# A graph network on one NeuronCore: spreading the indices of empty slots, and handling selectors four at a time in two attention passes

## The chip, the cores and the metric

The kernel runs on one core of one Trainium2 chip. The metric is the device time of one execution in microseconds (us); smaller is better. All tensors are float32.

## The reference, cut to what matters

A graph of 3125 nodes with 256 features and 50000 edges (src, dst, edge_weight) goes through four residual layers. Each normalises x, takes a relu, and adds the output of a graph layer. What every layer has at its heart is a gather of rows by edge and a sum over edges:

```python
x = x + L0(h)   # sum over dst of edges into src: adj_val * (h @ W)[dst]
x = x + L1(h)   # two graph convolutions, 256 and 512 wide, with gelu
x = x + L2(h)   # two graph convolutions with edge weights
# L3, attention:
z = (h @ W_s.T)[src] + (h @ W_t.T)[dst]
e = leaky_relu(z, 0.2) @ W_attn.T
alpha = exp(e - max over src) / (sum of it over src)
x = x + segment_sum(h[src] * alpha[:, None], dst) @ W_fc.T + b_fc
```

## The kernel before, in words

**Slots.** The 3125 nodes are 25 tiles of 125. The edges are sorted into slots by the tile of their destination, and once more by the tile of their source. A chunk is 128 slots of one tile; there are 416 chunks, 26 turns of a loop over 16 (GROUP). 50000 edges fill some 404 chunks in part or whole; the slots left over, 3248 of 53248, are padding, and the last 12 or so chunks hold nothing else. The index of a padded slot is 0 (`src_idx`, `dst_idx`), and its local node number is -1 (`src_loc`, `dst_loc`), so that it matches no node. The sorting by destination is unpacked on DVE in `unpack_targets` (lines 1280 to 1294), the sorting by source in the setup block (lines 676 to 690).

**Gathers.** For each chunk GpSimd issues an indirect DMA (line 891) that reads 128 rows of a table in HBM, one to a partition, into one of 16 buffers in `G`. Its 128 indices come from `stage`, into which ACT (line 863) or DVE (line 871) copies them a quarter, four chunks, at a time. A quarter may be staged when the chunks that used its buffers before are done. So GpSimd's queue waits for staging once in four gathers.

**Seven passes** gather: five are `sum_over_edges` (tables 0 to 4), in which a chunk's rows are multiplied by a selector (a 128x125 matrix of zeros and ones built on DVE from the local numbers, lines 903 and 905) on PE (line 954), and the sum is added on DVE to the rows of the chunk's tile (lines 988 and 990). The last two are the attention's, and their steps are written out by hand: `run_steps` calls, for every engine, `step(it, r)` for each chunk r of turn it, and a step names chunks ahead and behind by fixed offsets.

**Scoring pass** (table_pt, chunks by source). Per chunk: DVE builds the selectors of four chunks in one operation (`build_four`, line 1480); PE turns each (`turn`, line 1485) into bank 4 or 5; ACT copies it into SBUF (`copy_turned`, line 1491 or 1494), into one of four places; PE expands the own rows of the tile with it and adds the gathered rows (`expand`, lines 1500 and 1503, banks 0 to 3); DVE takes the score (`take_score`, line 1519); ACT makes a grid of it (line 1594), PE turns that (line 1570, banks 6 and 7), DVE takes the maximum over four chunks (line 1635) and ACT the exponentials (line 1602). Before line 1500 PE waits for the copy, the gather (`arrived`) and the score of the chunk four before.

**Weighing pass** (table_src, chunks by destination). The same up to the score; in even chunks DVE adds the gathered rows (line 1510) instead of PE. ACT then makes the weight (lines 1775 and 1781) and scales the rows (line 1786), PE multiplies by the selector (`multiply`, line 1756) into bank 6 or 7 in turn, and DVE adds the sum to x (`add`, line 1805). DVE's step r is: build the selectors of chunks r+8 to r+11 (if r is a multiple of 4), add the gathered rows of r, score r-1, add the sum of r-5, stage the indices of r+8 to r+11 (if r is a multiple of 4). PE's step r is: expand r+1, turn r+3, multiply r-4, which waits for the addition of r-6.

**Tile numbers.** PE and DVE read the tile of each chunk into a register (`tile_of`, line 910): a load and some register steps of their sequencers. The value that a wait compares with is worked out by a register step too, where no register holds it yet; such steps stand under the line of the wait.

## Time and profile before

| | before |
|---|---|
| median of 3 runs | 5005.49 us (5005.48 to 5007.48) |
| the profiled execution | 5002.66 us |
| its span, first to last instruction | 5000.9 us |
| PE busy | 4271.1 us (85%) |
| DVE busy | 3294.6 us (66%) |
| ACT busy | 1575.8 us (32%) |
| GpSimd (POOL) busy | 3120.6 us (62%) |
| moved by DMA | 536.40 MB, mean 107 GB/s |
| mean granted clock of PE | 0.881 of full speed |

Engines: PE is the matmul engine, PEld its weight loads, DVE the vector engine, ACT the scalar engine, POOL is GpSimd, and a q behind a name is that engine's sequencer, which waits, branches and computes registers. "L891" is line 891 of the kernel. An arrow `out<-in` names what an operation writes and reads; behind it stand the shapes. In brackets or behind a bar stands the idle time of the engine just before, and what ended it; "issue" is time in which nothing that the profile shows was waited for.

### The profile page before, as it was taken

To read this page: it belongs to the slowest core of one execution; us is meant where nothing else is said; L and a number is where in the kernel's file an instruction comes from. 1 tells how busy PE (TensorE), PEld (TensorE's weight loads), DVE (VectorE), ACT (ScalarE), POOL (GpSimd) and SP (SyncE) were. 2 spreads that over 40 slices of the span, in tenths; PEclk is the share of its full clock that TensorE was granted. 3 is DMA by queue.
4 is the path that set the end of the run, shared out by engine and by line. 5 is a ranking of instruction groups with operands and counts; after the bars stand their busy time and mean duration, and the time that the engine had idled before them with its cause. 6 is when DMAs were issued, how large, how long until landed. Compare 5 with 4: busy or idle time off the path is not lost. (4 is left out here: it accounts for less than half of the span.)

```text
span 5000.9 us, 95009 instructions
## 1 busy us (share of the span) xinstructions
PE 4271.1 (85%) x14285; PEld 2476.0 (50%) x14286; DVE 3294.6 (66%) x9212; ACT 1575.8 (32%) x5824; POOL 3120.6 (62%) x3147
## 2 busy tenths in 40 slices
PE   2999899948999988888978988789788999799996
PEld 1666555525555422222553334333347777576765
DVE  5676888867888657775345555566535666477775
ACT  5533222222222200000220001000026777566664
POOL 2884677736777447774037775677727777366664
PEclk9999999979999999999975566555679999899998
DMA  2100333333333357774023334333324333366665
GB/s 79 28 2 8 94 99 99 99 65 98 99 95 95 80 154 209 209 210 122 0 72 105 105 105 91 98 105 105 105 59 124 102 103 104 77 184 186 184 186 147
DMA packets 212830, 536.40 MB, mean 107 GB/s; under 512 B 57349, under 2 KB 88287, under 8 KB 212758
## 3 DMA queue, kind: packets, MB, share of 16 engines
q0 software_dynamic: 173600, 492.91, 36.4%
q1 hardware_dynamic: 35338, 41.28, 2.6%
q10 hardware_dynamic: 3820, 1.43, 0.1%
q8 instruction: 23, 0.38, 0.0%
q14 instruction: 49, 0.40, 0.0%
HBM read 501.79 MB, written 33.38 MB: 107 GB/s over the span
## 5 line engine op out<-in xcount | busy, mean ns | idle before, releaser
L891 POOL DMA_INDIRECT G<-table,stage x2080 | 2012.4, 968 | 1204.4 <-issue 662.7
L954 PE MATMUL bank<-G,sel 128*125 128x256 f32 (+2 forms) x4160 | 1847.2, 539 | 270.4 <-DMA G<-table,stage 155.2
L954 PEld LDWEIGHTS bank<-G,sel 128*125 128x125 f32 x4160 | 826.9, 228 | 1371.6 <-issue 495.6
L988 DVE TENSOR_TENSOR acc<-bank,acc 125x257 f32 (+2 forms) x1248 | 641.0, 514 | 459.4 <-PE bank L954 323.1
L1208 PE MATMUL bank<-G,acc 125*128 125x416 f32 x1600 | 719.1, 531 | 154.6 <-ACT acc L1244 83.2
L891 POOL DMA_INDIRECT G<-table_src,stage x416 | 402.4, 967 | 261.6 <-DVE stage L871 161.2
L863 ACT ACTIVATE stage<-src_idx 128x4 int32 (+1 forms) x416 | 82.6, 201 | 1505.8 <-PE bank L954 1466.8
L1244 ACT ACTIVATE acc<-acc,G 125x128 f32<-125x128 f32 x800 | 281.7, 392 | 782.9 <-DVE acc L1218 774.1
L891 POOL DMA_INDIRECT G<-table_pt,stage x416 | 406.4, 977 | 129.3 <-issue 127.1
L1208 PEld LDWEIGHTS bank<-G,acc 125*128 125x128 f32 x1600 | 270.0, 189 | 299.8 <-issue 179.1
L1519 DVE SCALAR_TENSOR_TENSOR G<-bank,wa_b 128x258 f32<-128x258 f32 x624 | 264.0, 423 | 206.6 <-PE bank L1503 198.4
L591 POOL DMA_INDIRECT records_s<-acc x225 | 297.5, 1322 | 149.1 <-issue 149.1
L1503 PE MATMUL bank<-G,ident 128*128 128x258 f32 x1248 | 376.4, 382 | 0.0
L1226 DVE TENSOR_SCALAR G<-iota_n,G 125x416 f32<-125x416 f32 x800 | 370.1, 463 | 0.1
L990 DVE SCALAR_TENSOR_TENSOR x<-bank,small,x 125x256 f32 x416 | 201.2, 484 | 208.2 <-PE bank L954 122.6
L1500 PE MATMUL bank<-acc 125*128 x832 | 270.6, 407 | 41.7 <-ACT acc L1491 22.7
L1500 PE MATMUL bank<-hbuf,acc 125*128 x832 | 271.4, 408 | 38.0 <-ACT acc L1494 20.5
L905 DVE TENSOR_SCALAR sel<-iota_n,dst_loc,ew 128x125 f32<-128x125 f32 x832 | 291.9, 352 | 9.2 <-issue 8.3
L903 DVE TENSOR_SCALAR sel<-iota_n,dst_loc 128x125 f32<-128x125 f32 x832 | 245.7, 296 | 35.0 <-PEq L526 35.0
L1503 PEld LDWEIGHTS bank<-G,ident 128*128 128x128 f32 x1248 | 239.3, 192 | 35.2
L1756 PE MATMUL bank<-G,acc 128*125 128x256 f32 x832 | 253.7, 386 | 1.2 <-DVE x L1805 1.2
L1805 DVE TENSOR_TENSOR x<-bank,x 125x256 f32 x416 | 175.9, 423 | 100.2 <-PE bank L1756 60.7
(276 smaller groups left out, 5666.5 us busy)
## 6 DMA issues: line engine op xcount, KB each, us to landing
G<-table,stage POOLq DMA_INDIRECT x2080
G<-table_pt,stage POOLq DMA_INDIRECT x416
G<-table_src,stage POOLq DMA_INDIRECT x416
table<-acc SPq DMA_DIRECT2D x25, 250.0 KB
table<-acc SPq DMA_DIRECT2D x50, 125.0 KB
records_s<-acc POOLq DMA_INDIRECT x225, 2.7
table_pt<-hbuf SPq DMA_DIRECT2D x25, 126.0 KB
table_src<-acc SPq DMA_DIRECT2D x1, 3149.4 KB
```

The source lines that it names most:

```text
L591: pool.indirect_dma_start(records_s, bass.IndirectOffsetOnAxis(ap=adr_s[:, c:c + 1], axis=0), rec_in_s[:, c, :], None).then_inc(sent[h], 16)
L891: pool.indirect_dma_start(gathered(width, r), None, table, bass.IndirectOffsetOnAxis(ap=stage[:, r:r + 1], axis=0))\
L905: return nc.vector.tensor_scalar(sel[:, r % NSEL, :], iota_n[:, 0:P], col(local, c, 1, 128), col(weight, c, 1, 128), ALU.is_equal, ALU.mult)
L954: nc.tensor.matmul(bank[r % NPS][0:P, 0:width], sel[:, r % NSEL, :], gathered(width, r), start=True, stop=True).then_inc(summed, 1)
L988: nc.vector.tensor_tensor(row, summed_in, row, ALU.add).then_inc(added, 1)
L1208: nc.tensor.matmul(bank[into][:, 0:CHUNKS], aside_part[:, r % 8, :], aside_chunk[:, r % 4, :], start=isinstance(j, int) and j == 0, stop=i ...
L1226: nc.vector.tensor_scalar(aside_chunk[:, r % 4, :], iota_n[0:P, :], col(chunk_d, j), None, ALU.is_equal)\
L1244: nc.scalar.activation(aside_part[:, r % 8, :], aside_hot[:, r % 8, :], ACT.Copy, scale=col(values, j))\
L1500: last = nc.tensor.matmul(bank[r % NPS][:, 0:WPT], turned_sel[r % NPS], at(own_rows, tile, 0, WPT), start=True, stop=not on_pe)
L1503: last = nc.tensor.matmul(bank[r % NPS][:, 0:WPT], ident[:, :], gathered(width, r, 0, WPT), start=False, stop=True)
L1519: nc.vector.scalar_tensor_tensor(z, bank[r % NPS][:, 0:WPT] if on_pe else z, 0.0, wa_b[:, :], ALU.max, ALU.mult, accum_out=escore[:, c:c + ...
L1756: nc.tensor.matmul(bank[6 + r % 2][0:P, 0:D], own_sel[r % GROUP], gathered(WSRC, r, WPT, WPT + D), start=True, stop=True).then_inc(summed, 1)
```

## The change

Three things. First, the index of a padded slot becomes 24 times its partition number instead of 0, so that the padded slots of a chunk read 128 rows spread over the table. Second, both attention passes turn four selectors into one bank (4) and copy them with one ACT operation of 125x512; they use eight places for turned selectors, and the turn waits for the copy of the four before. Third, in the weighing pass the sums rotate over banks 5, 6 and 7 (bank 6 for the last chunk of a turn), the addition comes one step later, `build_four` moves to steps 2, 6, 10 and 14 for the chunks r+6 to r+9, and staging moves to steps 1, 5, 9 and 13 (LEAD 7) ahead of the addition. The last two moves are made in the scoring pass as well, where ACT stages.

```diff
         cols = sb("cols", [128, 24])
+        spare_row = sb("spare_row", [128, 1])
...
         put_part = flat[0:P, 6000:6000 + 2 * PUTS * SLOTS].rearrange("p (k a b) -> p k a b", k=2, a=PUTS)
-        unpacked = aflat[:, 0:CHUNKS]
+        unpacked, spare = aflat[:, 0:CHUNKS], aflat[:, CHUNKS:2 * CHUNKS]
         rec_pad = flat[:, 6000:6000 + CHUNKS * REC].rearrange("p (c k) -> p c k", k=REC)
...
                                allow_small_or_imprecise_dtypes=True).then_inc(const_ready, 1)
+                nc.gpsimd.iota(spare_row[:, :], [[1, 1]], base=0, channel_multiplier=NODES // SLOTS,
+                               allow_small_or_imprecise_dtypes=True)
                 nc.gpsimd.memset(ones[:, :], 1.0).then_inc(const_ready, 1)
...
                 dve.wait_ge(rec_s_loaded, 16)
-                nc.vector.tensor_tensor(dst_idx[:, :], unpacked, rec_s[:, :, 0], ALU.add)
+                nc.vector.tensor_tensor(unpacked, unpacked, rec_s[:, :, 0], ALU.add).then_inc(unpack_own, 1)
                 dve.wait_ge(unpack_own, 4)
-                nc.vector.tensor_tensor(src_loc[:, :], src_loc[:, :], rec_s[:, :, 1], ALU.add)
+                nc.vector.tensor_tensor(src_loc[:, :], src_loc[:, :], rec_s[:, :, 1], ALU.add).then_inc(unpack_own, 1)
                 nc.vector.tensor_tensor(ew_s[:, :], bank[4][:, 0:CHUNKS], rec_s[:, :, 2], ALU.add)
+                dve.wait_ge(unpack_own, 6)
+                nc.vector.tensor_scalar(spare, src_loc[:, :], -1.0, spare_row[:, :], ALU.is_equal, ALU.mult).then_inc(unpack_own, 1)
+                dve.wait_ge(unpack_own, 7)
+                nc.vector.tensor_tensor(dst_idx[:, :], unpacked, spare, ALU.add)
...
             @block.tensor
             def _(pe):
...
         def unpack_targets(dve):
...
             records = bank[6][:, 0:CHUNKS]
-            spot = flat[:, 6000:6000 + CHUNKS]
+            spot, free = flat[:, 6000:6000 + CHUNKS], flat[:, 6000 + CHUNKS:6000 + 2 * CHUNKS]
             nc.vector.tensor_scalar(spot, records, 1.0 / SLOTS, 0.5 / SLOTS - 0.5, ALU.mult, ALU.add).then_inc(unpack_own, 1)
-            dve.wait_ge(unpack_own, 5)
+            dve.wait_ge(unpack_own, 8)
             nc.vector.tensor_scalar(spot, spot, ROUND, None, ALU.add).then_inc(unpack_own, 1)
-            dve.wait_ge(unpack_own, 6)
+            dve.wait_ge(unpack_own, 9)
             nc.vector.tensor_scalar(spot, spot, ROUND, None, ALU.subtract).then_inc(unpack_own, 1)
-            dve.wait_ge(unpack_own, 7)
-            nc.vector.tensor_copy(src_idx[:, :], spot)
+            dve.wait_ge(unpack_own, 10)
             nc.vector.scalar_tensor_tensor(dst_loc[:, :], spot, -float(SLOTS), records, ALU.mult, ALU.add)\
                 .then_inc(unpack_own, 1)
-            dve.wait_ge(unpack_own, 8)
+            dve.wait_ge(unpack_own, 11)
+            nc.vector.tensor_scalar(free, dst_loc[:, :], 0.0, spare_row[:, :], ALU.is_equal, ALU.mult).then_inc(unpack_own, 1)
             nc.vector.tensor_scalar(dst_loc[:, :], dst_loc[:, :], -1.0, None, ALU.add)
+            dve.wait_ge(unpack_own, 12)
+            nc.vector.tensor_tensor(src_idx[:, :], spot, free, ALU.add)
...
         def keep_weights(dve):
...
         WPT = D + 2
-        turned_sel = [acc[0:P, q, WPT:WPT + SLOTS] for q in range(NPS)]
+        QUAD = 4
+        first_turned = 2 * NPS + HALF
+        turned_sel = [acc[0:P, first_turned + q, WPT:WPT + SLOTS] for q in range(2 * QUAD)]
         a_built, a_turned, a_copied, expanded, zed, scored = (sem(f"att_{s}") for s in (
...
-        def turn(pe, it, r, before):
...
-            pe.wait_ge(a_built, it * GROUP + (before + r + 1))
-            nc.tensor.transpose(bank[4 + r % 2][0:P, 0:SLOTS], own_sel[r % GROUP], ident[:, :]).then_inc(a_turned, 1)
...
-        def copy_turned(act, it, r, before, flip):
-            act.wait_ge(a_turned, it * GROUP + (before + r + 1))
-            wait_if(act, expanded, it * GROUP + (before + r + 1 - NPS))
+        def turn_four(pe, it, r, before):
...
+            pe.wait_ge(a_built, it * GROUP + (before + r + QUAD))
+            wait_if(pe, a_copied, it * (GROUP // QUAD) + ((before + r) // QUAD))
+            for k in range(QUAD):
+                last = nc.tensor.transpose(bank[4][0:P, k * SLOTS:(k + 1) * SLOTS], own_sel[(r + k) % GROUP], ident[:, :])
+            last.then_inc(a_turned, 1)
...
+        def copy_four(act, it, r, before, flip):
...
+            quad = it * (GROUP // QUAD) + (before + r) // QUAD
+            act.wait_ge(a_turned, quad + 1)
+            wait_if(act, expanded, it * GROUP + (before + r - QUAD))
+            s = first_turned + r % (2 * QUAD)
+            out, in_ = acc[0:P, s:s + QUAD, WPT:WPT + SLOTS], bank[4][0:P, :].rearrange("p (a b) -> p a b", a=QUAD)
             if flip:
-                nc.scalar.activation(turned_sel[r % NPS], bank[4 + r % 2][0:P, 0:SLOTS], ACT.Identity,
-                                     bias=ones[0:P, 0:1], scale=-1.0).then_inc(a_copied, 1)
+                nc.scalar.activation(out, in_, ACT.Identity, bias=ones[0:P, 0:1], scale=-1.0).then_inc(a_copied, 1)
             else:
-                nc.scalar.activation(turned_sel[r % NPS], bank[4 + r % 2][0:P, 0:SLOTS], ACT.Copy).then_inc(a_copied, 1)
+                nc.scalar.activation(out, in_, ACT.Copy).then_inc(a_copied, 1)
...
         def expand(pe, own_rows, tile, it, r, uses, before, width, on_pe):
-            pe.wait_ge(a_copied, it * GROUP + (before + r + 1))
+            pe.wait_ge(a_copied, it * (GROUP // QUAD) + (before + r) // QUAD + 1)
             pe.wait_ge(arrived[r % GROUP], arrival(it, r, uses))
             wait_if(pe, scored, it * GROUP + (before + r + 1 - NPS))
-            last = nc.tensor.matmul(bank[r % NPS][:, 0:WPT], turned_sel[r % NPS], at(own_rows, tile, 0, WPT),
+            last = nc.tensor.matmul(bank[r % NPS][:, 0:WPT], turned_sel[r % (2 * QUAD)], at(own_rows, tile, 0, WPT),
                                     start=True, stop=not on_pe)
...
-        LEAD = 2 * QUARTER
+        LEAD = 2 * QUARTER - 1
...
         def is_ahead(it, r):
...
-            return r % QUARTER == 0 and not (isinstance(it, int) and it * GROUP + r < GROUP - LEAD)
...
-        QUAD = 4
+            return r % QUARTER == 1 and not (isinstance(it, int) and it * GROUP + r + LEAD < GROUP)
...
         o = flat.shape[1] - 4 * CHUNKS
...
                 def step(it, r):
...
                         expand(pe, acc, tile_of(pe, src_tile_i, it, r + 1), it, r + 1, uses1, 0, WPT, True)
-                    if valid(it, r + 3):
-                        turn(pe, it, r + 3, 0)
+                    if r % QUAD == 0 and valid(it, r + 4):
+                        turn_four(pe, it, r + 4, 0)
                     if valid(it, r - 4):
...
                 pe.wait_ge(rows_built, 5)
-                run_steps(pe, 3, 4, step)
+                run_steps(pe, 4, 4, step)
...
             @block.scalar
             def _(act):
...
                 def step(it, r):
-                    if valid(it, r + 2):
-                        copy_turned(act, it, r + 2, 0, True)
+                    if r % QUAD == 1 and valid(it, r + 3):
+                        copy_four(act, it, r + 3, 0, True)
                     if valid(it, r - 3):
...
                         exps(it, r - 7 - half, 2 * half + 1)
-                run_steps(act, 2, 9, step)
+                run_steps(act, 3, 9, step)
...
             @block.vector
             def _(dve):
                 def build(it, r):
-                    if r % 4 == 0:
-                        wait_if(dve, gridded, it * GROUP + (r + 4 - GROUP))
-                        build_four(src_loc, it, r, ALU.not_equal)
+                    wait_if(dve, gridded, it * GROUP + (r + QUAD - GROUP))
+                    build_four(src_loc, it, r, ALU.not_equal)
...
                 def score(it, r):
...
                         largest(it, r - 6)
-                    if valid(it, r + 8):
-                        build(it, r + 8)
+                    if r % QUAD == 2 and valid(it, r + 6):
+                        build(it, r + 6)
                     if last:
...
         WSRC = WPT + 1 + D
...
+        def sum_bank(r):
...
+            s = r % GROUP
+            return bank[5 + (1 if s == GROUP - 1 else s % 3)][0:P, 0:D]
...
         lowered, exped, weighed = (sem(f"weigh_{s}") for s in ("lowered", "exped", "weighed"))
...
             @block.tensor
             def _(pe):
                 def multiply(it, r):
+                    s = r % GROUP
+                    ago = 2 if s in (1, GROUP - 1) else 4 if s in (0, 2) else 3
                     pe.wait_ge(weighed, it * GROUP + (r + 1))
-                    wait_if(pe, added, it * GROUP + (before + r - 1))
-                    nc.tensor.matmul(bank[6 + r % 2][0:P, 0:D], own_sel[r % GROUP],
+                    wait_if(pe, added, it * GROUP + (before + r + 1 - ago))
+                    nc.tensor.matmul(sum_bank(r), own_sel[r % GROUP],
                                      gathered(WSRC, r, WPT, WPT + D), start=True, stop=True).then_inc(summed, 1)
...
                 def step(it, r):
...
                         expand(pe, hbuf, tile_of(pe, dst_tile_i, it, r + 1), it, r + 1, uses2, CHUNKS, WSRC, r % 2 == 0)
-                    if valid(it, r + 3):
-                        turn(pe, it, r + 3, CHUNKS)
+                    if r % QUAD == 0 and valid(it, r + 4):
+                        turn_four(pe, it, r + 4, CHUNKS)
                     if valid(it, r - 4):
...
                 pe.wait_ge(bias_added, spreads[0])
-                run_steps(pe, 3, 4, step)
+                run_steps(pe, 4, 4, step)
...
             @block.scalar
             def _(act):
...
                 def step(it, r):
...
                         lower(it, r - 2)
-                    if valid(it, r + 2):
-                        copy_turned(act, it, r + 2, CHUNKS, False)
+                    if r % QUAD == 1 and valid(it, r + 3):
+                        copy_four(act, it, r + 3, CHUNKS, False)
                     if valid(it, r - 2):
...
                         weigh(it, r - 3)
-                run_steps(act, 2, 3, step)
+                run_steps(act, 3, 3, step)
...
             @block.vector
             def _(dve):
...
                     row = at(x, tile, 0, D)
-                    nc.vector.tensor_tensor(row, bank[6 + r % 2][0:P, 0:D], row, ALU.add).then_inc(added, 1)
+                    nc.vector.tensor_tensor(row, sum_bank(r), row, ALU.add).then_inc(added, 1)
...
                 def step(it, r):
-                    if r % 4 == 0 and valid(it, r + 8):
-                        wait_if(dve, summed, it * GROUP + (before + r + 12 - GROUP))
-                        build_four(dst_loc, it, r + 8, ALU.is_equal)
                     if valid(it, r) and r % 2 == 0:
...
                         take_score(dve, WSRC, it, r - 1, CHUNKS, r % 2 == 0, r // 2 + 1)
-                    if valid(it, r - 5):
-                        add(it, r - 5, tile_of(dve, dst_tile_i, it, r - 5))
                     if is_ahead(it, r):
                         stage_quarter_on_vector(dve, src_idx, it, r + LEAD, summed, before)
+                    if r % QUAD == 2 and valid(it, r + 6):
+                        wait_if(dve, summed, it * GROUP + (before + r + 6 + QUAD - GROUP))
+                        build_four(dst_loc, it, r + 6, ALU.is_equal)
+                    if valid(it, r - 6):
+                        add(it, r - 6, tile_of(dve, dst_tile_i, it, r - 6))
                 for r in range(0, GROUP, QUARTER):
```

## Rows read from the trace of the kernel before

**Rows 1.** The table of stretches, the two attention passes; columns: stretch, length, each engine's busy us.

```profile
3756.30:4300.00 543.70, 499.59 (x2499) 423.76 (x2500) 322.09 (x1144) 402.89 (x1747) 406.43 (x416) 0.99 0.40 107
4364.40:4963.00 598.60, 552.60 (x2487) 416.27 (x2487) 460.42 (x1653) 397.50 (x1660) 402.39 (x416) 0.99 0.67 183
```

**Rows 2.** The table of stretches, table3 pass, body and end; last: PE clock, DMA share, GB/s.

```profile
3060.00:3075.00 15.00, 14.17 (x25) 5.93 (x24) 8.14 (x24) 0.62 (x3) 11.34 (x13) 0.50 0.36 105
3080.00:3089.00 9.00, 5.94 (x10) 2.47 (x10) 3.45 (x11) 0.00 (x0) 6.87 (x8) 0.50 0.93 77
```

**Rows 3.** The timeline: start us, length; table3's body, then ends of table2, table3, scoring.

```profile
3059.83 0.95 POOL L891 DMA_INDIRECT G<-table,stage  x1 [0.30 <-issue]
...
3062.64 0.49 PEld L954 LDWEIGHTS bank<-G,sel 128*125 128x125 f32 x2 [0.71 <-DVE sel L905]
...
2320.14 0.95 POOL L891 DMA_INDIRECT G<-table,stage  x1 [0.30 <-issue]
2327.79 2.34 PE L954 MATMUL bank<-G,sel 128*125 128x512 f32 x4 [0.47 <-DMA G<-table,stage]
...
3088.59 0.95 POOL L891 DMA_INDIRECT G<-table,stage  x1 [0.30 <-issue]
3096.07 2.51 PE L954 MATMUL bank<-G,sel 128*125 128x256 f32 x4 [0.63 <-DVE acc L988]
...
4290.26 0.94 POOL L891 DMA_INDIRECT G<-table_pt,stage  x1 [0.30 <-issue]
4299.49 0.60 PE L1503 MATMUL bank<-G,ident 128*128 128x258 f32 x2
```

**Rows 4.** Line 1484 in the middle of the weighing pass: count, duration, first and last start.

```profile
L1484 PEldq ALU_OP  x192: 32/32/32, 4578.4 to 4849.9; - x192
```

**Rows 5.** Groups of instructions of the scoring pass: busy us, mean ns, idle before.

```profile
L891 POOL DMA_INDIRECT G<-table_pt,stage x416 | 406.4, 977 | 129.3 <-issue 127.1 <-ACT stage L863 2.3
```

**Rows 6.** Waits of the weighing pass: us in total, times, longest.

```profile
POOL G L891 <- DVE stage L871: 161.2, 98, 73.2
...
PEld bank L1500 <- issue: 116.1, 240, 1.0
...
DVE acc L1480 <- PE bank L1756: 36.0, 99, 0.9
```

**Rows 7.** The chain through the middle of the weighing pass, by line.

```profile
by line: PE bank L1500 25.4%; PE bank L1756 19.1%; issue 13.7%; PE bank L1503 9.6%; ACT acc L1494 7.0%; DVEq L910 5.0%; PE bank L1485 4.8%; ACT G L1786 3.1%; DVE G L1510 3.0%; DVE G L1519 2.1%; ACT escore L1775 1.8%; ACT escore L1781 1.2%; 
```

**Rows 8.** Three register steps of PE's sequencer in one chunk of the weighing pass.

```profile
L1484 PEldq ALU_OP  x1: 32/32/32, 4606.8 to 4606.8; - x1
...
L63 PEldq ALU_OP  x1: 32/32/32, 4606.9 to 4606.9; - x1
...
L910 PEldq TENSOR_LOAD <-dst_tile_i x1: 302/302/302, 4607.1 to 4607.1; - x1
```

**Rows 9.** The timeline of PE in the weighing pass, starts of three expansions.

```profile
4609.73 0.70 PE L1500 MATMUL bank<-hbuf,acc 125*128 x2 [0.26 <-ACT acc L1494]
...
4611.24 0.60 PE L1500 MATMUL bank<-hbuf,acc 125*128 x2
...
4612.22 0.66 PE L1500 MATMUL bank<-hbuf,acc 125*128 x2
```

**Rows 10.** The timeline of the scoring pass, a long gather and what ran beside it.

```profile
4016.49 0.67 DVE L1480 TENSOR_TENSOR acc<-iota_n,src_loc 128x500 f32<-128x500 f32 x1
...
4016.63 1.35 POOL L891 DMA_INDIRECT G<-table_pt,stage  x1 [0.30 <-issue]
```

**Rows 11.** Groups of instructions, DVE's unpacking of the sorting by destination.

```profile
L1291 DVE SCALAR_TENSOR_TENSOR dst_loc<-G,bank 128x416 f32<-128x416 f32 x1 | 0.6, 579 | 0.0
...
L1286 DVE TENSOR_SCALAR G<-G 128x416 f32<-128x416 f32 x1 | 0.4, 377 | 0.0
```

**Rows 12.** Groups of instructions, two copies of ACT from a bank of 512.

```profile
L1491 ACT ACTIVATE acc<-bank,ones 125x128 f32<-125x128 f32 x416 | 155.7, 375 | 141.3 <-PE bank L1485 136.7
...
L1088 ACT ACTIVATE G<-bank 128x500 f32<-128x500 f32 (+1 forms) x50 | 23.2, 464 | 3.8 <-PE bank L1043 3.8
```

## The prediction

> **What bounds the kernel now.** I read the page first. The profiled execution took 5002.7 us (span 5000.9 and 1.8 around it), 2.8 under the median of 5005.5; the sum is made against 5002.7 and moved to the median by adding 2.8. Then I took the busy times pass by pass. Seven passes gather 416 chunks of 128 rows each; the change touches all seven through the table's indices, and two through their code. The two are the scoring pass (543.7 us) and the weighing pass (598.6 us) [rows 1].
>
> Next, the ends of the passes. In the body of the table3 pass the 16 DMA engines are busy 0.36 of the time at 105 GB/s; in its last 9 us they are busy 0.93 at only 77 GB/s [rows 2]. So a byte costs about 3.5 times as much there. The last chunks hold no edge: their 128 indices are all 0, and every descriptor reads the same table row. The consequence is seen by pairing, by count, each gather with its matmul. In the body the load of the selector starts 1.9 us after the gather's end (3060.8 to 3062.6), and with a matmul pair of 1.2 us the sum is done 3.1 us behind the gather. At the pass's end the last pair is done 9.0 us behind it (3089.5 to 3098.6) [rows 3]. Gathers are issued at the usual pace to the end, so these waits are the transfers'.
>
> Then the weighing pass. Its chunks go by at 271.5/191 = 1.42 us (first and last start of line 1484) [rows 4], while a gather costs GpSimd 0.98 + 0.31 = 1.29 us where it waits for nothing, as in the scoring pass [rows 5]. In the weighing pass GpSimd waits for the staging copy about 0.9 us in every fourth chunk: 161.2 us in 98 waits, 73.2 of it one wait at the start [rows 6]. So the gathers are ahead, and the consumer sets the pace. The chain through the middle of the pass is PE's matmuls, with 13.7% issue and 5% DVE's sequencer [rows 7]. Two things are in it. One is issue: the first weight load of an expansion waits 116.1 us in 240 times for PE's own sequencer [rows 6]; its register steps, 32 ns long but starting 0.1 us apart, and a read of the tile number of 0.3 us [rows 8] nearly fill a chunk. The other is a loop: DVE stands at build_four, 36.0 us in 99 waits, for a sum that PE has only just begun [rows 6]; then it builds 0.68 us, so its additions and the staging copy are late; and PE's next multiply needs the addition of two chunks before, because there are two banks. Expansions start 0.98 us apart where neither bites and 1.51 where one does [rows 9]. In one turn of 16 chunks PE's sequencer stands after a multiply in three of them, for some 0.55 us each; so I estimate 1.7 us of the turn's 22.8 us for the loop, near three times the difference of those two steps.
>
> The scoring pass runs at 20.5 us per 16 chunks. GpSimd there does 16 x (0.95 + 0.30) = 20.0, the usual gather [rows 3], plus 0.4 for one gather of 1.35 us in the 16 [rows 10], and never waits to speak of (2.3 us in the pass) [rows 5]. It is within 2% of GpSimd's own pace.
>
> **The change part by part.**
> (1) Spread indices. The first unpacking adds one operation on 128x416 and turns the sum into the index into a third step; the nearest rows are 0.38 and 0.58 us. The second unpacking drops a copy (0.38) and adds 0.38 + 0.58 [rows 11]. Both lie on the path. I take +1.0 and +0.7 us, bounds +1.0 and +2.5 together. The small iota on GpSimd lies under the loads at the start: 0, with its cover gone 0.5. In return the empty chunks arrive at the body's pace. Ends against the body's 3.1 us: table3 9.0 - 3.1 = 5.9; table2 9.0 - 3.9 (by the same pairing its matmul starts 2.8 us behind its gather) = 5.1; table0, table1 and table4, three that repeat the pattern, 6.9, 5.3 and 5.6; scoring 8.9 - 4.4 = 4.5, where the pipeline is deeper [rows 3]. Sum 33.3 us. The weighing pass is consumer bound to its end: 0. Bounds: 0 if 24 rows apart is no better than one row, 36 if scoring follows its gathers at 3.1.
>
> (2) Four selectors at once. In each four chunks PE's sequencer loses three register steps of line 1484 (0.3 us) and their waits. It gains a wait for the copy, and the wait of each expansion for its score loses the value that line 1484 had computed, so that a step of 0.1 us comes back in most chunks of the weighing pass. In scoring the tile index supplies that value. I set the weighing pass's balance at 0, bounds -0.05 and +0.04 us per chunk. On ACT four copies of 375 ns become one of about 464 (the row of 128x500) [rows 12], about 0.26 us per chunk less; ACT is 0.74 busy in scoring [rows 1], and PE there stands about 0.45 us per four chunks for ACT's exponentials, behind these copies. So scoring becomes GpSimd's: 20.0 to 20.5 us per 16 instead of 20.5, of which I take half, 26 x 0.23 = -6 us. Bounds -13 and +31 (rival D).
>
> (3) Three banks, addition a step later, build and staging moved. build_four now waits for a sum three steps old, staging stands before the addition, and a multiply needs the addition of three chunks before (two in two chunks of 16). What is late next is PE's sequencer: 22.8 - 1.7 = 21.1 us per 16. I add 0.2 for the two tight chunks, where DVE has five operations of about 0.4 us and the build ahead of the addition. 26 x (22.8 - 21.3) = -39 us. Bounds: 0 if the wait only moves, and -60 at GpSimd's 20.5 per 16. The staging copy comes one step later against the expansions; GpSimd has slack for it in the weighing pass (it waits now), and in scoring the lead of the gathers can shrink by that.
> The drains grow by one step each: +0.5 us.
>
> Sum: +1.7 - 33.3 - 6 - 39 + 0.5 = -76 us; 5002.7 - 76 = 4926.7, and 4929.5 on the median's scale. I give 4930.
>
> **The rivals.**
> B. The weighing pass keeps its pace: issue is 13.7% of its chain, and the register steps that come back (0.04) with a renewed wait of DVE eat the loop's 0.1 us. For it: DVE's sequencer does its own tile read per chunk. Against it: DVE's 36 us at build_four has nothing behind it. Gain 33 + 6 - 2: 4969.
> C. Rows 24 apart are as slow as one row. For it: no row here shows a strided gather; against it: random rows run at 105 GB/s with the same packets. Gain 39 + 6 - 2: 4963. The Trainium skill, "DMA: Bandwidth & Descriptors", section "Latency and other measured facts", has slow pitches only from 2 MiB on; no run here shows it.
> D. Slower: the comparison of build_four holds up a gather in every four chunks. A gather whose start falls into line 1480 takes 1.35 us instead of 0.95; this happens once in 16 chunks now [rows 10]. In scoring the consumer will be slaved to the gathers, so the phase stays; if it is the bad one, four of four are hit: 20.0 + 1.6 = 21.6 us per 16, 26 x 1.1 = +29. In the weighing pass it costs 26 x 0.5 over my 21.3. That decides against the change only if C holds too and the four copies stall PE besides: 76 us over 208 groups is 0.37 us per group, the point from which the kernel is slower; at 0.45 per group, 5022. The Trainium skill, "SBUF — State Buffer", section "SBUF: two separate sides", says that a DVE operation with two SBUF inputs and a GpSimd operation that reads SBUF exclude each other for a whole instruction. By that rule the trace's long gathers are explained, and build_four, which reads two SBUF tensors, can cost up to 0.6 us in each group.
> E. The sequencer is relieved more than I count, and weighing runs at GpSimd's 20.5: 4908.
>
> **How the numbers follow.** My forecast 0.60, E 0.13, B 0.12, C 0.08, D and other mishaps 0.07 (half of it slower). The range goes from 4903 (E with the scoring pass at its bound) to 4974 (B with 5 us less from the ends). A measurement here tells about 0.2%, 10 us, from no change. All cases but D lie beyond that: faster 0.93, same 0.03, slower 0.04.
>
> **What would show it.** The last pair of each table pass done 3 to 4 us after the last gather, DMA engines at 0.36 and not 0.93; POOL's waits for the staging copy below 50 us beyond the first, build_four not waiting for PE, the multiplies' step at 21.3 us per 16; 104 copies of 125x512 per pass near 0.47 us; scoring below 540 us. I am wrong if the ends stay at 9 us, if lines of the sequencer grow in the weighing pass, or if gathers longer than 1.3 us appear four times in 16.

## The result and the profile after

The changed kernel took 4975.4 us (median of 5 runs, 4972.4 to 4981.5) where the kernel before took 5005.5 us beside it: ratio 0.9944, 95% interval 0.9932 to 0.9956. It is faster by 28 us (22 to 34), where I had given 4930 and a gain of 75. The profiled execution took 4979.7 us, its span 4978.0.

**The ends of the passes** first. The timeline of table3's end (start us, length), answering to [rows 3]:

```profile
3079.29 0.95 POOL L898 DMA_INDIRECT G<-table,stage  x1 [0.30 <-issue]
3079.80 3.58 PE L961 MATMUL bank<-G,sel 128*125 128x256 f32 x6 [0.17 <-DMA G<-table,stage]
```

and of the scoring pass's end:

```profile
4272.02 0.94 POOL L898 DMA_INDIRECT G<-table_pt,stage  x1 [0.30 <-issue]
...
4275.58 0.60 PE L1520 MATMUL bank<-G,ident 128*128 128x258 f32 x2
```

The last pair is done 3.1 us behind its gather (3083.4 - 3080.2) instead of 9.0, and in scoring 3.2 instead of 8.9. The table of stretches for the last 10 us of table3 (last: clock, DMA share, GB/s), where before the share was 0.93 at 77 GB/s [rows 2]:

```profile
3073.00:3083.00 10.00, 8.52 (x16) 3.72 (x16) 4.30 (x12) 0.00 (x0) 5.67 (x6) 0.59 0.30 92
```

**The two attention passes** have not moved. The table of stretches, windows of the same kind as in [rows 1]:

```profile
3736.30:4280.00 543.70, 515.25 (x2504) 409.29 (x2504) 324.11 (x1150) 346.58 (x1452) 407.38 (x416) 0.99 0.38 107
4340.00:4939.00 599.00, 547.37 (x2487) 415.43 (x2487) 468.74 (x1652) 398.54 (x1346) 395.48 (x416) 0.99 0.67 183
```

ACT is 56 us less busy in scoring, and nothing comes of it. For the weighing pass's pace I take a register step that TensorE's sequencer makes once in a turn of 16 chunks (count, duration ns, first and last start):

```profile
L1514 PEldq FUSED_REGOPS  x13: 42/42/42, 4577.2 to 4851.0; - x13
```

273.8/12 = 22.82 us a turn, against 22.74 before (271.5/191 x 16 from [rows 4]) and 21.3 in my forecast. The waits of the middle of the pass (4575 to 4850; us, times, longest) say what has changed:

```profile
PEld bank L1517 <- issue: 50.6, 109, 1.1
...
POOL G L898 <- DVE stage L878: 45.9, 46, 1.6
...
DVE x L1828 <- PE bank L1779: 16.6, 48, 0.4
...
PEld bank L1779 <- DVE x L1828: 10.0, 12, 0.8
PE bank L1779 <- DVE x L1828: 5.1, 12, 0.4
```

build_four's wait for a sum [rows 6] is gone. New is the multiply, line 1779, standing for an addition, line 1828: 12 times in 12 turns, 0.8 us each. The timeline shows one:

```profile
4603.58 0.67 DVE L1491 TENSOR_TENSOR acc<-iota_n,dst_loc 128x500 f32<-128x500 f32 x1
...
4604.17 0.41 DVE L1828 TENSOR_TENSOR x<-bank,x 125x256 f32 x1
...
4604.50 0.42 DVE L1536 SCALAR_TENSOR_TENSOR G<-G,wa_b 128x258 f32<-128x258 f32 x1
...
4604.65 0.70 PE L1517 MATMUL bank<-hbuf,acc 125*128 x2
...
4605.28 0.42 DVE L1828 TENSOR_TENSOR x<-bank,x 125x256 f32 x1 [0.36 <-issue]
...
4605.76 0.29 PEld L1779 LDWEIGHTS bank<-G,acc 128*125 128x125 f32 x2 [0.82 <-DVE x L1828]
...
4606.80 0.19 PEld L1517 LDWEIGHTS bank<-hbuf,acc 125*128 125x128 f32 x1 [0.75 <-issue]
```

This is chunk 15 of a turn. It shares its bank with chunk 13, whose addition DVE makes in this very step, from 4605.28 to 4605.70; TensorE starts at 4605.76. Counting the multiplies of the pass shows that all of these stands are chunk 15's. The next expansion then starts 2.16 us after the last one (4604.65 to 4606.81). In run e18 below, where no multiply stands, the same two expansions start 1.19 us apart (4586.61 to 4587.80). I read the difference as the sequencer's, which could not run ahead while it stood.

### The profile page after: what moved, and what is told of

Its sections match the earlier page's. It is cut to its first block and busy times, and to the rows that moved or that the text cites. A ratio compares the mean times of both kernels' runs of the same rounds, so it can differ in the third digit from the quotient of the medians.

```text
span 4978.0 us, 93781 instructions
## 1 busy us (share of the span) xinstructions
PE 4320.2 (87%) x14285; PEld 2465.7 (50%) x14286; DVE 3297.1 (66%) x9215; ACT 1517.5 (30%) x5200; POOL 3112.3 (63%) x3148
## 3 DMA queue, kind: packets, MB, share of 16 engines
q10 hardware_dynamic: 3820, 1.43, 0.1%
## 5 line engine op out<-in xcount | busy, mean ns | idle before, releaser
L961 PE MATMUL bank<-G,sel 128*125 128x256 f32 (+2 forms) x4160 | 1882.9, 545 | 206.8 <-DMA G<-table,stage 99.4
L898 POOL DMA_INDIRECT G<-table_src,stage x416 | 395.5, 951 | 263.4 <-DVE stage L878 160.9
```

The lines of the kernel that those rows point to most:

```text
L898: pool.indirect_dma_start(gathered(width, r), None, table, bass.IndirectOffsetOnAxis(ap=stage[:, r:r + 1], axis=0))\
L961: nc.tensor.matmul(bank[r % NPS][0:P, 0:width], sel[:, r % NSEL, :], gathered(width, r), start=True, stop=True).then_inc(summed, 1)
```

## The experiments

18 kernels, each in 4 to 11 runs beside the kernel before; all ratios are to that one. "Weighing" and "scoring" are us per 16 chunks in the profiled execution. A difference of 1 us there is 26 us of time, 0.0052 of the ratio. The changed kernel has 22.82, 20.60 and 0.9944.

| run | weighing | scoring | ratio (95%) |
|---|---|---|---|
| e1 spread indices only | 22.67 | 20.47 | 0.9935 (0.9921 to 0.9948) |
| e2 shared values | 22.84 | 20.49 | 0.9953 (0.9940 to 0.9967) |
| e3 late multiply | 21.99 | 20.60 | 0.9902 (0.9886 to 0.9917) |
| e4 = e2 + e3 | 21.68 | 20.49 | 0.9879 (0.9864 to 0.9894) |
| e5 = e4, build behind add, step 3 | 23.31 | 20.51 | 0.9975 (0.9964 to 0.9985) |
| e6 = e4, build behind add, step 1 | 21.67 | 20.50 | 0.9891 (0.9876 to 0.9906) |
| e7 = e2, build behind add, step 3 | 22.56 | 20.52 | 0.9938 (0.9924 to 0.9951) |
| e8 node row in PSUM | 22.73 | 20.00 | 0.9930 (0.9916 to 0.9943) |
| e9 part 3 taken back in weighing | 22.13 | 20.61 | 0.9919 (0.9906 to 0.9931) |
| e10 two banks | 28.43 | 20.62 | 1.0236 (1.0223 to 1.0249) |
| e11 = e4, staging behind add | 20.84 | 20.51 | 0.9852 (0.9840 to 0.9865) |
| e12 = e4 + e8 | 21.67 | 20.00 | 0.9870 (0.9856 to 0.9884) |
| e13 = e9 + three banks | 21.83 | 20.56 | 0.9891 (0.9876 to 0.9906) |
| e14 staging behind add | 22.83 | 20.62 | 0.9958 (0.9945 to 0.9972) |
| e15 = e3 + e14 | 21.23 | 20.57 | 0.9876 (0.9861 to 0.9891) |
| e16 = e11 + e8 | 20.87 | 20.00 | 0.9830 (0.9817 to 0.9844) |
| e17 = e13, add one step later | 23.90 | 20.60 | 1.0001 (0.9992 to 1.0010) |
| e18 changed kernel, add at r - 5 | 21.53 | 20.59 | 0.9884 (0.9869 to 0.9899) |

### e1: the spread indices alone

The kernel before with `spare_row` and the two unpackings of the change, nothing else.

> The kernel before with the spread indices alone. Theory A (the ends give all that was gained, the two attention passes nothing): about 33 us less than before, 4972 us, ratio 0.9934, with pages of 2 to 4 us behind each last gather. Theory B (the four-at-once and three-bank parts are worth something, and the spread less than its shorter ends show): only 10 to 20 us less, 4985 to 4995 us. Theory C (the two parts cost time, which the spread hides): more than 36 us less, below 4969 us.

4970.8 us against 5001.7: 31 us less (26 to 40 by the ratio). My terms for this part, +1.7 and -33.3, make 31.6. So this one part gives the whole gain of the change, and the other two together give nothing (0.9944 against 0.9935, within both intervals).

### e2 to e4: the two suspects in the weighing pass

e2 counts the quad semaphores in chunks, so that waits find their values already in a register:

```
-            wait_if(pe, a_copied, it * (GROUP // QUAD) + ((before + r) // QUAD))
+            wait_if(pe, a_copied, it * GROUP + (before + r))
...
-            pe.wait_ge(a_copied, it * (GROUP // QUAD) + (before + r) // QUAD + 1)
+            pe.wait_ge(a_copied, it * GROUP + (before + r // QUAD * QUAD + QUAD))
```

(with increments of QUAD on a_turned and a_copied). e3 multiplies a step later:

```
-                    if valid(it, r - 4):
-                        multiply(it, r - 4)
+                    if valid(it, r - 5):
+                        multiply(it, r - 5)
```

> The changed kernel with the semaphores of the four-at-once transposes and copies counted in chunks again, so that TensorE's waits share their register values: 5 fewer sequencer steps in a turn of 16 chunks of the weighing pass, 4 fewer in the scoring pass, the same work. Theory A (TensorE's sequencer carries the weighing pass, and the values that are no longer shared cost it about 0.5 us a turn): weighing 22.3 us per 16 chunks, 13 us less than the changed kernel, 4962 us. Theory B (the late additions alone set the pace): 22.8 us per 16, no difference, 4975 us.

> The changed kernel with the multiplication of the weighing pass one step later (chunk r - 5 instead of r - 4), which gives the additions a whole step more before the bank is wanted again; instructions the same. Theory A (one stand of 0.95 us in each turn, at the second chunk that has the same bank as the one two before it): 21.9 us per 16, 25 us less than the changed kernel, 4951 us. Theory B (the additions are late everywhere, so that three banks bring the loop back in another place, and a later multiplication only moves staging and selector building): 22.6 to 23.2 us per 16, 4970 to 4985 us. Theory C (staging a step later holds the gathers): slower than the changed kernel, over 4980 us.

> Both edits together. Theory A: the savings add up, 21.3 to 21.5 us per 16 chunks in the weighing pass, 4937 to 4941 us. Theory B: no more than the better of the two alone, because another engine (GpSimd's gathers or VectorE) takes over at 21.9 us per 16 or above.

Theory A of e2 failed: 4978.3 us, five steps fewer bring nothing while TensorE stands for the addition anyway. e3 gave 21.99 and 4953.5 us, as its theory A had it, and with most of the stand out of the way the shared values were worth 0.31 us a turn (e4, 4940.2 us; I had expected 0.5). The five steps were free while the sequencer had a stand to wait out, and cost some 0.06 us each (0.31/5) once most of it was gone.

### e5 to e7: moving the selector building

In all three the block `if r % QUAD == 2: build_four(... r + 6 ...)` stands behind the addition: in step 3 for r + 5 (e5, e7) or in step 1 for r + 7 (e6).

> The kernel with shared values and late multiplication, and on VectorE the selector building of the weighing pass behind the addition of the step after (step 3 of 4 instead of ahead of the addition of step 2). The late multiplication left two stands of 0.5 and 0.4 us a turn, both for an addition. Theory A (they are the additions that stand behind the selector building): both go, 21.7 becomes 20.9 us per 16 chunks, 20 us less than that kernel, 4920 us. Theory B (VectorE's sequencer, which loads a tile number for each addition, makes them late wherever the building stands): 21.5 to 21.7 us per 16, 4936 to 4940 us. Theory C (selectors come too late for the transposes at the step behind): over 21.7 us per 16, slower than 4940 us.

> The same with the selector building behind the addition of step 1 of 4: it is done two steps earlier and the additions of steps 2 and 3 come after it. Theory A (what matters is how near the building stands ahead of the additions of chunks 13 and 15): between the two, 21.1 to 21.5 us per 16, as the scoring of step 2 starts late and the addition of step 3 has partly caught up. Theory B: as before, 21.7. Theory C (late selectors): cannot show here, the building is earlier.

> Shared values and the building behind the addition of step 3, the multiplication where the change has it. Theory A (the stand of 1.0 us a turn is there because the addition of chunk 13 comes behind the building): most of it goes, 22.85 becomes 21.9 to 22.2 us per 16, 4955 us. Theory B (the multiplication asks for chunk 13's addition too early whatever stands ahead of it): 22.6 to 22.9, 4972 to 4978 us.

e5 went the way of its theory C. The waits of its middle (4575 to 4850) have TensorE's transposes standing for the selectors once a turn, which e4 does not show:

```profile
PEld bank L1498 <- DVE acc L1491: 4.8, 12, 0.4
```

These stands are 0.4 us a turn of the 1.6 that e5 lost. For the rest the trace names no other engine: ahead of the first weight load of the expansions it has 69.0 us of issue, where e4 has 48.5.

e6 changed nothing: building is not what makes the additions of e4 late. e7 took 0.28 us a turn off e2, not 0.7 or more, and the stand stayed, once a turn and as long as in the changed kernel:

```profile
PEld bank L1778 <- DVE x L1827: 10.4, 13, 0.8
```

So the place of build_four was not its cause: what stays is the order of steps, in which chunk 15 asks for an addition of its own step.

### e9 and e10: part 3 taken back, and the tight condition everywhere

e9 leaves the four-at-once part and takes back banks, addition, building and staging in the weighing pass. e10 changes the banks of the changed kernel alone:

```
-            return bank[5 + (1 if s == GROUP - 1 else s % 3)][0:P, 0:D]
+            return bank[6 + s % 2][0:P, 0:D]
...
-                    ago = 2 if s in (1, GROUP - 1) else 4 if s in (0, 2) else 3
+                    ago = 2
```

> The changed kernel with the third part taken back in the weighing pass alone: two sum banks, additions at chunk r - 5, selector building and staging in step 0 of 4 as before; transposes and copies stay four at once. Theory A (the four-at-once part is worth nothing to the weighing pass, and the third part trades one loop for another): 22.6 to 22.9 us per 16 chunks, within 6 us of the changed kernel's 4973 us on this chip. Theory B (the third part did gain, and the four-at-once part ate it): 23.3 us per 16 or more, 4985 us or more. Theory C (the third part costs, the four-at-once part gains): below 22.4, under 4963 us.

> The changed kernel with the sums of the weighing pass on two banks instead of three, all else as changed, so that every chunk has the tight condition (the addition two chunks before) that only two in sixteen have. Theory A (a chunk that asks for the addition two before stands about 0.9 us where additions are late, behind the building and behind VectorE's tile loads, and less elsewhere): 16 times 0.1 to 0.9 us more, 24 to 30 us per 16 chunks, over 5000 us. Theory B (the pass is carried by the engines' instructions, and the banks matter little): 22.8 to 23.2 us per 16, under 4985 us.

e9 went by theory C, 4959.4 us: 22.13, faster than the changed kernel and than e1. The four-at-once part gains 0.5 us a turn and part 3 costs 0.7. The chain through 4600 to 4800 shows what is gone with the first; e1 and then e9:

```profile
by line: PE bank L1509 25.4%; PE bank L1765 19.2%; issue 13.0%; PE bank L1512 9.6%; ACT acc L1503 7.0%; DVEq L917 5.2%; PE bank L1494 4.9%; ACT G L1795 3.2%; DVE G L1519 3.0%; DVE G L1528 2.2%; ACT escore L1784 1.8%; ACT escore L1790 1.2%; 
```

```profile
by line: PE bank L1517 41.5%; PE bank L1779 31.4%; PE bank L1520 16.0%; PE bank L1498 7.9%; issue 3.4%
```

ACT's copies of single selectors (L1503, 7.0%) and all that hung on them are off the chain; what is left is TensorE's. But the copies are not the only thing that changed. The waits of the same stretch (4575 to 4850) show that the loop of build_four and the additions is weaker too; e1 and then e9, which has no wait of the multiply for an addition:

```profile
DVE acc L1489 <- PE bank L1765: 14.1, 49, 0.5
...
PEld bank L1765 <- DVE x L1814: 4.2, 24, 0.2
```

```profile
DVE acc L1491 <- PE bank L1779: 7.1, 38, 0.2
```

No run separates the two, so which of them gives the 0.5 us is open. In e10 every chunk has what two in sixteen have in the changed kernel, and a turn takes 5.6 us more, 284.3/10:

```profile
L1514 PEldq FUSED_REGOPS  x11: 42/42/42, 4572.4 to 4856.7; - x11
```

With the old time of addition, two banks cost e9 nothing of the kind (22.13). The tight condition is dear only with the later addition.

### e13, e17, e18: which piece of part 3 costs

e13 is e9 with the change's three banks. e17 adds to it the addition at r - 6, building and staging still at their old places. e18 is the changed kernel with one edit:

```
-                    if valid(it, r - 6):
-                        add(it, r - 6, tile_of(dve, dst_tile_i, it, r - 6))
+                    if valid(it, r - 5):
+                        add(it, r - 5, tile_of(dve, dst_tile_i, it, r - 5))
```

> As e9 (old order of addition, building and staging, four-at-once transposes), but with the sums over three banks as in the change. Theory A (the third bank gains where the addition stays at r - 5, and it was the addition one step later that cost): the 0.9 us a turn that TensorE's sequencer still stands in e9 go for the most part, 22.1 becomes 21.2 to 21.5 us per 16 chunks, 16 to 24 us less than e9, 4936 to 4943 us. Theory B (the stands are VectorE's loop of staging and tile loads, whatever the bank): 22.0 to 22.2, as e9, 4959 us.

> e13 (four at once, three banks, building and staging where they were) with the addition at chunk r - 6 instead of r - 5. Theory A (the later addition cost: a multiplication that asks for the addition two chunks before asks for one that VectorE makes in the same step): 22.6 to 23.2 us per 16 chunks, 20 us or more above e13, 4967 us or more, with a stand of 0.8 us or more of TensorE's sequencer at chunk 15. Theory B (the moved building and staging cost): 21.8 to 22.0, 4947 us, as e13.

> The changed kernel with the addition at chunk r - 5 again, building and staging where the change put them. Theory A: 21.8 to 22.0 us per 16 chunks, 22 us less than the changed kernel, 4950 us. Theory B: 22.6 or more, 4970 us or more.

With three banks, per turn of 16 chunks:

| | old places of building and staging | the change's places |
|---|---|---|
| addition at r - 5 | 21.83 (e13) | 21.53 (e18) |
| addition at r - 6 | 23.90 (e17) | 22.82 (the change) |

The later addition costs 2.1 us in one column and 1.3 in the other. The third bank gains 0.3 (e9 to e13, 4947.0 us; I had expected 0.6 to 0.9), the new places 0.3 or 1.1. e17 took 5000.9 us, the time of the kernel before, and e18 4942.1. The waits of the same stretch (4575 to 4850) name the place. e17:

```profile
DVE acc L1491 <- PE bank L1779: 25.7, 23, 1.3
PEld bank L1779 <- DVE x L1828: 17.3, 23, 0.8
```

e18, where no line has the multiply waiting for an addition:

```profile
PEld bank L1517 <- issue: 47.8, 127, 0.9
...
DVE x L1828 <- PE bank L1779: 22.5, 51, 0.5
POOL G L898 <- DVE stage L878: 20.4, 27, 0.9
```

In e17 both tight chunks of every turn stand, 1 and 15 by the count of multiplies (23 times in 11.5 turns), and build_four waits again besides. In the changed kernel only chunk 15 stands. The second stand, 0.8 us, is as large as the difference between the two columns, 2.1 and 1.3.

### e14, e15, e11: staging, and the price of the register values

The edit of all three moves `if is_ahead(it, r): stage_quarter_on_vector(...)` behind the addition: in the changed kernel (e14), in e3 (e15), in e4 (e11).

> Shared values and late multiplication, with VectorE's staging copy of step 1 behind the addition instead of ahead of it, so that its sequencer loads the tile number (0.87 us) before it stands for the multiplication of chunk 15, not after. Theory A (in e4 and e6, which are alike at 21.7 us, the loop is: multiplication of 15, VectorE stands for it at the staging, loads the tile number, adds, and TensorE's multiplication of chunk 1 waits): the second stand of 0.4 us a turn goes, 21.1 to 21.4 us per 16, 8 to 15 us less than e4, 4926 to 4932 us. Theory B (staging 1 us later holds the gathers): over 21.7 us per 16 and more waiting of GpSimd. Theory C (both sequencers are full at 20.8 and what is left comes from their coupling anywhere): 21.6 to 21.7, no difference from 4940 us.

> The changed kernel with one edit: VectorE's staging copy of the weighing pass behind the selector building and the addition instead of ahead of them. Theory A (the stand of 1.0 us at chunk 15 hangs on the addition of chunk 13, two steps behind the staging): little, 22.5 to 22.8 us per 16 chunks, 0 to 8 us less than the changed kernel. Theory B (staging ahead of the tile load is the piece of the third part that cost): 21.9 or less, 24 us less, 4949 us or less.

> e11 without the shared values. Theory A (no stand is left, TensorE's sequencer alone carries the pass, and its five extra steps with one more wait show in full): 20.9 becomes 21.2 to 21.4 us per 16 chunks, 9 to 13 us more than e11. Theory B (hidden): 20.9, as e11.

In the changed kernel it is worth nothing (its chunk 15 stands as before, 10.0 us in 12 waits, and so hangs on the addition, as theory A had it), with the late multiplication 0.8 us a turn (21.99 to 21.23, 21.68 to 20.84), more than I had expected. Where the multiply comes late, DVE stands for it at the staging, once a turn in e3, and no longer in e15:

```profile
DVE stage L878 <- PE bank L1779: 6.0, 13, 0.5
```

In that order DVE loads the tile number only afterwards, so that the next tight addition is late. This last link is read from the order of the code and from the gain; no wait in the trace names it. e11 against e15 is the price of the unshared values with nothing to hide it: 0.39 us a turn for five steps, some 0.08 us each, ratio 0.9852 against 0.9876, 12 us. The steady pace is read from one register step per turn, e15 and then e11:

```profile
L1514 PEldq FUSED_REGOPS  x14: 42/42/42, 4581.6 to 4857.6; - x14
```

```profile
L1513 PEldq ALU_OP  x14: 36/36/36, 4576.1 to 4847.0; - x14
```

In e11 the chain through 4600 to 4800 is TensorE and nothing else but 2.8% issue:

```profile
by line: PE bank L1516 38.9%; PE bank L1778 33.2%; PE bank L1519 16.9%; PE bank L1498 8.3%; issue 2.8%
```

### e8 and e16: the scoring pass, and all that was kept

e8 gives the scoring pass's build_four its row of node numbers from PSUM bank 5, free in that pass (one copy ahead of the loop):

```
-            nodes = iota_n[:, 0:P].rearrange(...
+            nodes = (iota_n[:, 0:P] if row is None else row).rearrange(...
...
-                    build_four(src_loc, it, r, ALU.not_equal)
+                    build_four(src_loc, it, r, ALU.not_equal, bank[5][:, 0:P])
```

> The changed kernel with one operand of the scoring pass's selector building (the row of node numbers) in a free PSUM bank instead of SBUF; same instructions otherwise. Theory A (gathers are longer beside a VectorE operation whose operands all lie in SBUF, and GpSimd carries the scoring pass): the 76 long gathers of the pass go (median 1056 ns, to 946), GpSimd's excess of 16.8 us with them, 20.6 becomes 20.0 to 20.1 us per 16 chunks, 12 to 16 us less than the changed kernel, 4961 us. Theory B (long gathers are hidden, TensorE's sequencer carries the pass): the long gathers go, the pass stays at 20.5 to 20.6, no difference. Theory C (what counts is two SBUF sides in the same stretch, not the kind of operand): long gathers stay.

> Shared values, late multiplication, staging behind the addition, and the row of node numbers in PSUM in the scoring pass. The sum of what the runs showed: weighing 20.9, scoring 20.0 us per 16 chunks, 7 to 12 us less than e11: 4917 us, ratio to the kernel before 0.983. A rival: GpSimd or VectorE, now close behind TensorE, give part of it back, 4925 us.

In the changed kernel a gather that starts inside build_four is long in 82 of 89 cases, and less so the later it starts; the timeline:

```profile
3950.37 0.67 DVE L1491 TENSOR_TENSOR acc<-iota_n,src_loc 128x500 f32<-128x500 f32 x1
3950.58 1.27 POOL L898 DMA_INDIRECT G<-table_pt,stage  x1 [0.30 <-issue]
...
3955.43 0.67 DVE L1491 TENSOR_TENSOR acc<-iota_n,src_loc 128x500 f32<-128x500 f32 x1
3955.91 1.01 POOL L898 DMA_INDIRECT G<-table_pt,stage  x1 [0.30 <-issue]
```

The same in e8, and then the durations (min/median/max ns) of all 416 gathers of the pass, in the changed kernel and in e8:

```profile
3952.17 0.67 DVE L1491 TENSOR_TENSOR acc<-bank,src_loc 128x500 f32<-128x500 f32 x1
3952.52 0.95 POOL L898 DMA_INDIRECT G<-table_pt,stage  x1 [0.30 <-issue]
```

```profile
L898 POOL DMA_INDIRECT G<-table_pt,stage x416: 942/946/1962, 3736.3 to 4272.0; - x139
```

```profile
L898 POOL DMA_INDIRECT G<-table_pt,stage x416: 942/946/961, 3726.7 to 4250.0; - x139
```

No long gather is left, and first to last start takes 523.3 us instead of 535.7. By the ratios e8 is 7 us faster than the change, with an uncertainty as large, and e16 11 us faster than e11; the pass itself is 12 us shorter, the low end of theory A. e16 has all four edits and was measured at 4916.4 us against 5001.0: 85 us less than the kernel before and 57 less than the change by their ratios. e12, the same without the staging edit, gave 4933.2 us, where I had expected 4928.

## Why the prediction was wrong

**Right: the ends.** The transfers of empty chunks were slow because all their descriptors read one row: with the indices spread and nothing else changed, e1 is 31 us faster, for my 31.6. Rival C is out.

**Off: "I set the weighing pass's balance at 0"** for the four-at-once part. It gains 0.5 us a turn, 0.034 us a chunk, which lies inside my bounds, and -14 us in all (e1 to e9). The register steps that come back are real, 0.3 to 0.4 us a turn for shared values once nothing hides them (e3 to e4, e15 to e11), but I priced only the sequencer. ACT's four copies stood in the chain with 7.0% [rows 7], and build_four's waits halved with them; neither was in my sum. The one copy in place of four was under-estimated, 599 ns in the weighing pass and 689 in scoring for the 464 that I took:

```profile
L1511 ACT ACTIVATE acc<-bank 125x512 f32<-125x512 f32 x104 | 62.2, 599 | 115.0 <-PE bank L1498 115.0
```

```profile
L1509 ACT ACTIVATE acc<-bank,ones 125x512 f32<-125x512 f32 x104 | 71.7, 689 | 195.8 <-PE bank L1498 195.8
```

**Wrong, and the step that failed: "I add 0.2 for the two tight chunks".** The loop at build_four was there, and it went. Without the later addition the kernel runs at 21.53 us a turn (e18), close to my 21.3. The later addition brings 1.3 us a turn back, 26 x 1.3 = 34 us of the 45 that I missed by. Scoring is most of the rest. Counting steps would have shown it. Chunk c is multiplied in TensorE's step c + 4. A tight multiply is that of c + 2, in step c + 6, and it needs the addition of c. Before, DVE made that addition in its step c + 5; in the change it makes it in step c + 6, the step of the multiply that waits for it, behind a scoring operation and a tile load. For 12 of the other 14 chunks the third bank gives a step and the later addition takes it away again; chunks 0 and 2, which ask for the addition four before, gain one; the tight ones only lose. I priced the tight chunks by DVE's busy time around them, not by which step of which engine the two ends of the wait stand in.

That e18 comes near my 21.3 is in part luck. I had 1.7 us for the loop and nothing for the four selectors at once; from e1 to e18 the runs show 1.1 in all, of which 0.5 came with the four selectors, 0.3 with the third bank and 0.3 with the new places. And a sign that I had named did not come: GpSimd's waits for the staging copy in the weighing pass are 160.9 us, against 161.2 before [rows 6].

**Scoring: the wrong limit.** I took -6 us, "So scoring becomes GpSimd's"; the pass went from 20.47 to 20.60 per 16 chunks. It was GpSimd's already. GpSimd's idle time before its gathers was 129.3 us [rows 5], 0.31 each, which is its own issue step, so relieving ACT could give nothing. What the pass takes over 20.0 is lengthened gathers, rival D's mechanism, and I misread its state before: by start times in the trace not one gather in 16 but 100 of the 416 start inside build_four. 26 of them start in its first 0.3 us and take 1.23 us or more, 27 start up to 0.53 us into it and take 0.96 to 1.09, and 47 start later and take the usual 0.94 to 0.96. In the changed kernel these groups are 25, 60 and 4 (three of the 25 start within 0.06 us of build_four and are not lengthened). So more gathers are long, 76 above 1 us instead of 31, but each by less, and the sum is near the same, some 14 us (not the 16.8 that I put down for e8) against 13, or 0.5 us a turn. e8 takes this price away and the pass runs at 20.00, my lower bound. The rule of the Trainium skill that I had cited for D ("SBUF — State Buffer", section "SBUF: two separate sides": a DVE operation with two SBUF inputs and a GpSimd operation reading SBUF exclude each other) fits this: the same comparison with one input in PSUM lengthens none.

**Put together**, in us: ends and unpacking -31, four at once in weighing -14, third bank -8, places of building and staging -8, later addition +34, scoring +3: -24, where -28 (22 to 34) was measured. Rival B's figure, 4969, was nearest, and what it named ("a renewed wait") is what happened, though of TensorE for DVE. I gave it 0.12, because I argued from what the change removes and not from where each wait of the new order begins and ends.

**Open.** e13's sequencer still stands about 0.4 us a turn ahead of expansions, which I did not pursue. The waits of e5 show that selectors can come too late, not how much slack there is. Two sums in the halves of one bank, for a rotation over four, were not tried. Why chunk 1 stands in e17 and not in the changed kernel was not traced. Nor was it shown what in the four-at-once part gives the 0.5 us a turn.

## What to carry to other kernels

Where a buffer rotates over a number that does not divide the loop body, write down for each tight slot the step in which the waiting instruction stands and the step in which the awaited one is made; here moving either by one step was worth more than the buffer (0.8 to 2.1 us a turn against 0.3). Padding that points at one address was a hot spot at the end of every pass of gathers; spread it. Saved sequencer steps showed only once no stand covered them, so measure them last. And before giving an engine relief, look whether the engine that sets the pace ever waits for it.

## What the runs showed of the hardware

A gather of 128 rows on GpSimd takes 942 to 961 ns beside a DVE comparison that reads one operand from PSUM (e8). Beside the same comparison from SBUF alone it takes 1.2 to 1.43 us if it starts 0.06 to 0.3 us into it (one took 1.96), and 942 to 952 ns if it starts in its last 0.14 us (changed kernel). DVE's own time does not change (674 and 676 ns). Descriptors that all read one HBM row kept the DMA engines 0.93 busy at 77 GB/s [rows 2]; with rows 24 apart the share in the last 10 us of that pass is 0.30 at 92 GB/s. A copy of 125x512 from PSUM by ACT takes 599 ns, with a bias operand 689; a copy of 125x128 takes 271 ns (e1), with a bias operand 375 [rows 12].
